# Attention gated by a feed-forward network: normalising with a shift in PSUM, and the last head pair's sums by columns of ones

## What was changed

DVE's normalisation is x * rstd + shift with the shift read from PSUM, in place of (x - mean) * rstd; NB.0 goes ahead of MO.2. The shift is computed in two instructions, the half for ScalarE first. GpSimd clears `less_max`, now one step wider, before it splits the first weights. The semaphores of the weight splits are one for each chunk, the constants have one each for eps and the identity, and `recip` and `sums_wide` are double. The last slot subtracts the maxima by one product of 256 columns for each head, ahead of the others. The last pair's sums are products with 64 columns of ones, which leave every sum on the 64 partitions that need it; slots 4 and 5 are summed by PE from `prob` and no longer added by DVE. DVE inverts 256 columns at a time and scales from the PSUM banks.

```diff
 pe:
-  "PV.7.3 PV.7.4 O.0 LL.0 O.1 O.2 O.3 O.4 LL.1 O.5 LR.0 PV.7.5 LR.1 O.6 LO.0 LO.1",
+  "PV.7.3 LL.0 PV.7.4 PV.7.5 LL.1 O.0 O.1 O.2 O.3 O.4 O.5 O.6 LO.0 LO.1",
 act:
-  "S.7.4 S.7.5 LE.0 LE.1",
+  "S.7.4 S.7.5",
 dve:
-  "MO.0 MO.1 VA.0 NA.0 MO.2 NB.0 MO.3 VA.1 NA.1 NB.1 X.0 X.1 ..."
+  "MO.0 MO.1 VA.0 NA.0 NB.0 MO.2 MO.3 VA.1 NA.1 NB.1 X.0 X.1 ..."
-  "... M.7.4 M.7.5 RR.6 LL.0 A.7.4 A.7.5 LL.1 LP LZ.0 LZ.1", "LO.0 LO.1",
+  "... M.7.4 M.7.5 RR.6 LL.0 LZ.0 LL.1 LP LZ.1", "LO.0 LO.1",
 pool:
-  "WS.1 A.0.1 ..."
+  "FH FL W1S WS.0 WS.1 A.0.1 ..."
...
-            nc.gpsimd.memset(eps_sb[:, :], EPS).then_inc(const_ready, 1)
+            nc.gpsimd.memset(eps_sb[:, :], EPS).then_inc(eps_ready, 1)
...
             nc.gpsimd.memset(ones_r[:, :].bitcast(F32), 1.0).then_inc(aux_ready, 1)
-            (first weights: high part, low part)
             for i in range(3):
                 nc.gpsimd.memset(less_max[i][:, :].bitcast(F32), 0.0).then_inc(aux_ready, 1)
...
+                    if s == NS - 1:
+                        for h in (0, 1):
+                            row = lm[lo_half(h), OWN - 2 * STEP:OWN]
+                            both = bass.AP(row.tensor, row.offset, [list(row.ap[0]), [STEP, 2], [1, 2 * STEP]])
+                            mm(pair_of(e)[:, h, 0:4 * STEP], ones_r[lo_half(h), :], both, start=True, stop=False)
...
+                        products = [(kh, qh), (kl, qh), (kh, ql)] + [(ones_r, lm)] * (s < NS - 1)
...
                 if e[0] == "LL":
-                    pe.wait_ge(summing, LAST * SUMS + (SUMS if i else SUMS_AFTER[FIRST_HALF_SLOTS - 1]))
+                    pe.wait_ge(summing, LAST * SUMS + SUMS_AFTER[FIRST_HALF_SLOTS - 1])
...
-                    for n, (h, t) in enumerate(last_columns(i)):
-                        last = mm(last_bank[i][:, n:n + 1], acc[LAST % 2][:, h, t * P:(t + 1) * P], ones[:, 0:1],
-                                  start=True, stop=True)
+                    for h in (0, 1):
+                        last = mm(last_bank[i][lo_half(h), 0:HALF], ones[:, :],
+                                  acc[LAST % 2][:, h, i * HALF:(i + 1) * HALF], start=True, stop=(i == 0))
+                    if i:
+                        pe.wait_ge(masked, PAIRS * NS)
+                        for s in range(FIRST_HALF_SLOTS, NS):
+                            for j, col in SLOTS[s][0]:
+                                for h in (0, 1):
+                                    last = mm(last_bank[i][lo_half(h), STEP * j - HALF:HALF], ones[:, :],
+                                              prob[:, (LAST * NS + s) % RING, h, col:col + queries_of(j)],
+                                              start=False, stop=(j == TILES - 1))
                     last.then_inc(last_sums, 1)
-                if e[0] == "LR": ...
...
-                nc.vector.scalar_tensor_tensor(out=shift[:, some], in0=mean_var[:, some, 0], scalar=-1.0,
-                                               in1=rstd[:, some], op0=ALU.mult, op1=ALU.mult)\
+                late, soon = (slice(i * TILES // 2 + k, i * TILES // 2 + k + EACH) for k in (EACH, 0))
+                nc.vector.scalar_tensor_tensor(out=shift[:, late], ...).then_inc(shift_ready, 1)
+                nc.vector.scalar_tensor_tensor(out=shift_ps[:, soon], ...).then_inc(shift_seen, 1)
...
-                    nc.vector.tensor_scalar(x_nat[:, t, :], x_nat[:, t, :], mean_var[:, t, 0:1], rstd[:, t:t + 1],
-                                            ALU.subtract, ALU.mult).then_inc(xn_ready, 1)
+                    nc.vector.scalar_tensor_tensor(out=x_nat[:, t, :], in0=x_nat[:, t, :], scalar=rstd[:, t:t + 1],
+                                                   in1=shift_ps[:, t:t + 1].to_broadcast([P, D]),
+                                                   op0=ALU.mult, op1=ALU.add).then_inc(xn_ready, 1)
...
-                    nc.vector.reciprocal(recip_last[:, i * QT:(i + 1) * QT], last_bank[i][:, 0:QT])\
+                    nc.vector.reciprocal(recip_last[:, i * HALF:(i + 1) * HALF], last_bank[i][:, 0:HALF])\
...
-                    nc.vector.tensor_tensor(z[:, LAST, half], z_last[:, half], last_bank[i][:, 0:HALF], ALU.mult)\
+                    nc.vector.tensor_tensor(z[:, LAST, half], last_z[i][:, 0:HALF], recip_last[:, half], ALU.mult)\
```

More of the change, by code:

```diff
@@ L166, in attention_gated_by_ffn @@
         halves_before[e] = sum(entry[other] == entry[e] for other in work[:use[e]])
+    first_of = {}
+    for e in order_pe:
+        if e[0] in ("K", "Q", "V"):
+            first_of.setdefault(("w", e[1] if e[0] == "V" else e[1] // 2), e)
+        if e[0] == "K":
+            first_of.setdefault(("x", e[2]), e)
     split_no = {e: n for n, e in enumerate([e for e in order("act") if e[0] in ("K", "Q")])}
@@ L185, in attention_gated_by_ffn @@
         q_lo = [sb(f"q_lo{i}", [P, OWN], F32R) for i in range(3)]
-        less_max = [sb(f"less_max{i}", [P, OWN], F32R) for i in range(3)]
+        less_max = [sb(f"less_max{i}", [P, OWN + STEP], F32R) for i in range(3)]
         ones_r = sb("ones_r", [P, P], F32R)
@@ L212, in attention_gated_by_ffn @@
         h_sb = [recip_wide[0], recip_wide[1], prob[:, RING - 1, 0, :], prob[:, RING - 1, 1, :]]
-        sums_wide = sb("sums_wide", [P, OWN // 2])
-        recip = sb("recip", [P, 2 * OWN // P])
+        sums_wide = [sb(f"sums_wide{i}", [P, OWN // 2]) for i in (0, 1)]
+        recip = [sb(f"recip{i}", [P, 2 * OWN // P]) for i in (0, 1)]
         gate = sb("gate", [P, OWN])
@@ L224, in attention_gated_by_ffn @@
         ident = sb("ident", [P, P])
-        ones = sb("ones", [P, 32])
+        ones = sb("ones", [P, DH])
         part_max = [sb(f"part_max{i}", [P, 2, QT]) for i in (0, 1)]
@@ L230, in attention_gated_by_ffn @@
         turned = [sb(f"turned{i}", [P, 2, QT, BLOCK]) for i in (0, 1)]
-        recip_last = sb("recip_last", [P, 2 * QT])
-        z_last = sb("z_last", [P, OWN])
+        recip_last = sb("recip_last", [P, OWN])
         warm = prob[:, 0, 0, :]
@@ L243, in attention_gated_by_ffn @@
         seen_ps = psum("seen_ps")
+        shift_ps = seen_ps[:, STEP:STEP + TILES]
         x_in = [sem(f"x_in{i}") for i in range(PARTS)]
@@ L250, in attention_gated_by_ffn @@
         shift_ready = sem("shift_ready")
+        shift_seen = sem("shift_seen")
         xn_act = sem("xn_act")
@@ L258, in attention_gated_by_ffn @@
         warm_ready = sem("warm_ready")
-        spread = sem("spread")
-        z_last_out = sem("z_last_out")
         z_last_done = sem("z_last_done")
@@ L263, in attention_gated_by_ffn @@
         last_recip = sem("last_recip")
+        eps_ready = sem("eps_ready")
+        ident_ready = sem("ident_ready")
         const_ready = sem("const_ready")
@@ L271, in attention_gated_by_ffn @@
         x_hi = sem("x_hi")
-        w_hi_done = sem("w_hi_done")
-        w_lo_done = sem("w_lo_done")
+        w_hi_done = [sem(f"w_hi_done{r}") for r in range(CHUNKS)]
+        w_lo_done = [sem(f"w_lo_done{r}") for r in range(CHUNKS)]
         w1_hi_done = sem("w1_hi_done")
@@ L326, in sums_of @@
             return first + [(last_z[1], max(STEP * j, HALF), OWN, j == TILES - 1)]
-        def last_columns(i):
-            return [(h, t) for h in (0, 1) for t in range(i * QT // 2, (i + 1) * QT // 2)]
         def bank_of(e):
@@ L378, in _ @@
                     sp.wait_ge(sums_free, p + 1)
-                    sp.dma_start(recip[:, :], sums_wide[0:P:32, :]).then_inc(sums_in, 16)
+                    sp.dma_start(recip[p % 2][:, :], sums_wide[p % 2][0:P:32, :]).then_inc(sums_in, 16)
                 if e[0] == "RB":
@@ L382, in _ @@
                     sp.wait_ge(recip_done, p + 1)
-                    sp.dma_start(recip_rows[p % 2].rearrange("h (m c) -> (h m) c", m=P // 2), recip[:, :])\
+                    sp.dma_start(recip_rows[p % 2].rearrange("h (m c) -> (h m) c", m=P // 2), recip[p % 2][:, :])\
                       .then_inc(r_out, 16)
@@ L407, in _ @@
             nc.gpsimd.affine_select(out=ident[:, :], in_=ident[:, :], compare_op=ALU.not_equal, fill=1.0,
-                                    base=0, pattern=[[-1, P]], channel_multiplier=1).then_inc(const_ready, 1)
+                                    base=0, pattern=[[-1, P]], channel_multiplier=1).then_inc(ident_ready, 1)
             nc.gpsimd.memset(ones[:, :], 1.0).then_inc(const_ready, 1)
@@ L430, in _, with split_w @@
-            pool.wait_ge(w_hi_done, 1)
-            nc.gpsimd.tensor_tensor(w_lo[:, 0, OTHERS], w_raw[:, 0, OTHERS], w_hi[:, 0, OTHERS].bitcast(F32),
-                                    ALU.subtract).then_inc(w_lo_done, 1)
-            for e in order("pool"):
+            def split_w(r):
+                pool.wait_ge(w_hi_done[r], 1)
+                cols = slice(0, 3 * CHUNK) if r else OTHERS
+                nc.gpsimd.tensor_tensor(w_lo[:, r, cols], w_raw[:, r, cols], w_hi[:, r, cols].bitcast(F32),
+                                        ALU.subtract).then_inc(w_lo_done[r], 1)
@@ new lines, in _ @@
+            for e in order("pool"):
```

(86 more changed lines are left out.)

12 lines of the change are left out of this document (removed), and 10 rows, old and new, of the table ORDER.

## The computation

```
xn = layernorm(x)                                  # over the last axis, eps 1e-5
k, q, v = W_K xn, W_Q xn, W_V xn                   # 16 heads of 64
attn = softmax(causal(k . q) / 8)
s = W_O . concat(v . attn)
g = silu(relu(xn W1 + b1) W2 + b2)                 # 128 -> 512 -> 128
out = x + s * g
```

## The kernel as it stood

| what | value |
|---|---|
| time, median of 3 runs | 156.64 us |
| span of the profiled execution, slowest core (6) | 153.8 us |
| spans of the eight cores | 151.5 to 153.8 us |
| granted TensorE clock, all cores | 0.996 to 1.000 |
| PE busy (share of the span) | 146.8 us (95%) |
| DVE busy | 107.6 us (70%) |
| ACT busy | 99.4 us (65%) |
| POOL busy | 88.4 us (58%) |
| chain that ended last | PE 91%, DMA 3%, DVE 3% |

### One profiled run, no edit

How to read it: one execution, slowest core, us unless ns; L and a number is a source line. 1 busy time by engine, 2 the same in 40 slices (tenths; PEclk the granted TensorE clock), 3 DMA queues, 4 the chain that set the end, 5 groups by cost and what they waited for, 6 DMA issues and landing times.

```text
span 153.8 us, 3323 instructions; the slowest of 8 cores (151.5 to 153.8 us)
## 1 busy us (share of the span) xinstructions
PE 146.8 (95%) x1212; PEld 105.6 (69%) x1212; DVE 107.6 (70%) x287; ACT 99.4 (65%) x191; POOL 88.4 (58%) x87
## 2 busy tenths in 40 slices
PE   6959999999999999999999999999999999999990
PEld 5558788476966857983667678894778596686560
DVE  2684788449799794898997776589786524942454
ACT  3349669896694799689356876597688798040010
POOL 4239200000199699306996798089999999997020
PEclk9999999999999999999999999999999999999999
DMA  4997000000000000000010011001000021102202
GB/s 135 220 316 253 7 0 6 2 0 0 4 0 0 0 4 0 0 4 1 1 70 6 1 38 37 0 14 58 5 0 0 5 69 44 31 10 61 75 0 68
DMA packets 5372, 5.94 MB, mean 39 GB/s; under 512 B 2412, under 2 KB 3436, under 8 KB 5356
## 3 DMA queue, kind: packets, MB, share of 16 engines
q1 hardware_dynamic: 5068, 5.47, 12.3%
q10 hardware_dynamic: 288, 0.26, 0.6%
HBM read 5.41 MB, written 0.29 MB: 37 GB/s over the span
## 4 chain that ended last, share of the span: by engine, by line
PE 91%; DMA 3%; DVE 3%; issue 0%; SPq 0%; DVEq 0%
PE pair L598 26%; PE z_ps L613 20%; PE pair L580 9%; PE pair L476 4%; PE pair L485 4%; PE pair L481 4%; PE pair L635 4%; DMA tokens<-x 3%; PE pair L545 3%; PE pair L623 3%; PE pair L546 2%; PE pair L547 2%; PE pair L567 2%; PE pair L613 2%; DVE tokens L821 2%; PE z_ps L501 1%
## 5 line engine op out<-in xcount | busy, mean ns | idle before, releaser
L453 POOL TENSOR_TENSOR acc<-acc,prob 128x768 f32<-128x768 f32 (+5 forms) x44 | 52.5, 1193 | 6.1 <-DVE prob L901 1.1
L755 ACT ACTIVATE prob<-pair 128x896 f32<-128x896 f32 (+4 forms) x48 | 37.3, 812 | 15.0 <-PE pair L598 14.7
L613 PE MATMUL z_ps<-prob,vals 128*64 128x256 f32 (+7 forms) x240 | 32.5, 406 | 0.0
L613 PEld LDWEIGHTS z_ps<-prob,vals 128*64 128x64 f32 x240 | 15.2, 136 | 15.1 <-issue 10.2
L446 POOL COPY acc<-prob 128x128 f32<-128x128 f32 x8 | 2.3, 291 | 40.3 <-DVE prob L901 31.3
L883 DVE TENSOR_REDUCE part_max<-pair 128x2 f32<-128x1024 f32 x16 | 19.4, 1223 | 7.0 <-PE pair L580 6.8
L901 DVE SCALAR_TENSOR_TENSOR prob<-prob,seen_ps 128x128 f32<-128x128 f32 (+1 forms) x56 | 15.4, 298 | 10.5 <-ACT prob L755 10.5
L876 DVE CUSTOM_DVE_ANT_0 pair<-pair,consts_sb,part_max 128x256 f32<-128x256 f32 (+1 forms) x32 | 18.4, 624 | 4.4 <-PE pair L580 4.4
L674 ACT ACTIVATE less_max<-turned 4x128 fp32r<-4x128 f32 x64 | 19.6, 306 | 1.9 <-DVE turned L956 1.0
L598 PE MATMUL pair<-q_hi,k_hi 64*128 64x448 f32 (+7 forms) x128 | 20.4, 314 | 0.0
L598 PE MATMUL pair<-less_max,ones_r 64*128 64x448 f32 (+7 forms) x128 | 20.3, 311 | 0.0
(11 more groups left out here) (103 smaller groups left out, 253.7 us busy)
## 6 DMA issues: line engine op xcount, KB each, us to landing
tokens<-recip_rows SPq DMA_DIRECT2D x14, 128.0 KB, 2.9
early<-wqkv SPq DMA_DIRECT2D x3, 384.0 KB, 8.6
wo_sb<-wo SPq DMA_DIRECT2D x1, 512.0 KB, 8.3
tokens<-x ACTq DMA_DIRECT2D x2, 128.0 KB, 3.9
tokens<-x SPq DMA_DIRECT2D x2, 128.0 KB, 3.7
early<-w SPq DMA_DIRECT2D x1, 256.0 KB, 5.1
early<-wqkv SPq DMA_DIRECT2D x1, 256.0 KB, 5.7
w_sb<-w SPq DMA_DIRECT2D x1, 256.0 KB, 7.2
```

The lines of the kernel that those rows point to most:

```text
L453: nc.gpsimd.tensor_tensor(a[:, :, q0:OWN], a[:, :, q0:OWN], prob[:, slot % RING, :, col:col + queries_of(j)], ALU.add)\
L613: last = mm(bank[lo_half(h), q0 % bank_queries(p):q0 % bank_queries(p) + q1 - q0], vals[(p // 2) % 2][:, j, (p % 2) * P + h * DH:(p % 2) * ...
L755: nc.scalar.activation(prob[:, slot % RING, :, 0:width], pair_of(e)[:, :, 0:width], ACT.Exp)\
```

## Forecast, written ahead of the run

The prediction took TensorE to bound the kernel (95% busy, chain of waits 91% PE). It summed 1.8 us at the start, 0.2 us for the last slot and 0.3 us at the end to 2.3 us, so 154.3 us, range 153.0 to 155.8.

## Measured

Run time went down by 0.8%.

The changed kernel took 153.89 us (median of 19 runs, 153.3 to 155.65 us); the kernel before took 156.59 us in the same comparison (19 runs, 154.38 to 176.33 us). The ratio is 0.992 with a 95% interval of 0.9892 to 0.9948, that is 1.2 us by 155.

A forecast was written before the change was run, and what follows sets the result against it.

The forecast's parts named there:

- the start: Clears before the weights, earlier normalise and a PSUM operand move the whole PE stream forward by 1.8 us.
- faster by over 1%: Outcome class for the whole kernel, chance 0.72; within 1% had 0.22, slower by over 1% 0.06.
- moves the whole PE stream forward: At the start, 1.8 us: contention removed, less a second shift instruction and a slightly longer normalise.
- Three edits: At the start: clears before the weights arrive, normalise ahead of the third part's moments, one operand from PSUM.
- the 2.1 us of contention: At the start, DVE's first normalisations take 2.72 us beside GpSimd's clears, 0.60 us when quiet; about 2.1 us goes.
- The last slot: Merged shift products save 0.8 us of PE work; with GpSimd saturated over the last third, 0.2 us credited.
- the end: One-column matmuls and spreads go, two GpSimd-fed sums come; PE saves near 1 us, 0.3 us gained.
- eight times 0.11 us: Last slot: one pair of small matmuls saved per head pair, some 0.11 us of pitch each, given as 0.8 us.
- The fear that GpSimd's saturation holds the new early sums: Last pair's sums wait behind slot 3 for adds ending at 138.75 us, with hardly any slack.
- The other brake: At the end, DVE's two full-width operations (0.69 us each) precede the second half's scaling, so the last product waits.
- The strongest way to no gain: GpSimd's chain holds the early sums and DVE the last scaling; the front's gain becomes waiting at the end, 156.3 us.

## Looking back

### Why the prediction was right on the time and, by the ratio, too high on the gain

**The main cause of the outcome is the start.** DVE's normalises of x no longer collide with GpSimd's clears and with its cast and subtraction of the first weights. With the start's edits alone on the kernel before, the ratio was 0.9923 (0.9883 to 0.9962); with everything but the start, 1.0025 (0.9969 to 1.0081). The forecast was 154.3 us with a range of 153.0 to 155.8; measured were 153.89 us and a ratio of 0.992 (0.9892 to 0.9948). The forecast gain was 2.3 us, or 1.5%, and "faster by over 1%" was given 0.72. By the ratio the gain is 1.2 us and within 1%; the two medians are 2.7 us apart. The time was in the range, the likeliest class was not the one that the ratio gives.

**The start, forecast at 1.8 us: the right mechanism, the wrong size.** The step that failed is that one core's stall was counted in full as what "moves the whole PE stream forward". The stall, a pair of normalises of 2.72 us instead of 0.60, was read on the slowest of eight cores. On the others the worse pair took 0.80 to 2.15 us, and the first projection started at 9.72 to 12.09 us over the cores. After, it starts at 9.80 to 10.97 us, set by when x lands (the moments begin at 3.4 to 4.3 us). The slowest start gained 1.1 us and the median of the cores 0.7 us, from 10.6 to 9.9. The time goes by the slowest core, but after the change that is another one, with another limit.

**Only a part of that stall was the clears.** The prediction names the clears of `less_max` beside the pair. The pair began at 6.48 us, the clears at 7.67; from 6.53 to 7.73 us GpSimd cast and subtracted the first weights, and that work stayed where it was. With the clears early but the normalise in its old form a pair that met the cast and the subtraction still took 1.24 us, on one core of eight.

**Where a collision was long it cost twice.** This the prediction did not see at all. With the start undone, one core's PE sat idle for 1.97 us for the transposes, and then its granted clock was 1.2 instead of 2.4 GHz for some 3.4 us. From the transposes to the first projection, at 13.42 us, it took 4.35 us; on the core on which the prediction rested, where an idle time of 1.72 us had left the clock at 1.00, it took 2.83 us, so about 1.5 us came on top. Six of 15 compared runs of the kernel before had a core with a mean clock of 0.989 and took 156.4 us in the mean, the other nine 154.8 us. With the start alone changed none of 11 had one, with the whole change none of 18, and with everything but the start seven of nine. That the kernel before comes out near 156.5 us in one run and near 154.5 us in the next goes with this.

**That the time came so near is in part luck.** The profiled execution from which the terms were read had no core at the lower clock and a slowest span of 153.8 us. The time of a compared run of the kernel before lies 1.8 to 1.9 us above its slowest span, so such an execution takes about 155.6 us (an estimate), and a core with a clock of 0.989 (spans of 154.3 to 154.8 us) goes with the 156.64 us from which the 2.3 us were taken off. The sum had no term for the clock. In means of compared runs, of two comparisons, the changed kernel's 154.0 us are 0.8 us below the runs of before without such a core and 2.4 us below those with one: the forecast 2.3 us is near the second for another reason than its own.

**Three edits were credited together with the 2.1 us of contention.** They overlap. With the clears early but the old normalise the kernel took 153.83 us; with the clears late but the new normalise 153.76 us. Without either, and only the normalise moved ahead of the moments, it took 155.22 us. With the clears late and the old normalise, all operands in SBUF, a pair that starts with the clears takes 1.75 us and ends 0.14 us behind them (1.61 us): DVE waits for the whole row of clears and does not merely go slower. With the new normalise, and the shift in PSUM, the pair takes 0.61 us in the middle of the clears. The Trainium skill says in "SBUF — State Buffer", SBUF: two separate sides, that VectorE and GpSimd take a shared pair of ports by an exclusive lock for a whole instruction, and that VectorE needs that pair only in a two-port mode or, against a GpSimd instruction that reads SBUF, with two SBUF inputs. The traces agree: 1.75 against 0.61 us for the normalise; and the small instruction that computes the shift, with two inputs in SBUF, took 0.16 us in the middle of a clear, which only writes, and 0.56 us beside the subtraction, which reads. By that the change of instruction may have been enough against the clears, and the operand in PSUM counts against the subtraction; no run took the two apart. The Trainium skill's page "VectorE: DVE Perf Modes", Why PSUM operands drop a tier, says that a PSUM operand costs the two-port mode; here, at 128 columns, the new form cost 0.01 us on a pair of 0.60.

**The last slot, credited at 0.2 us, and the end, at 0.3 us: 0.3 and 0.3 us.** They were measured on cores whose start was late enough not to meet anything else, those of the kernel with the start undone. From the first projection to the last pair's first value products they need 123.55 us (before 123.87), which the split semaphores and the doubled buffers may share with the last slot; from there to the last DVE instruction 15.31 us (before 15.61). In the prediction's working for the last slot eight times 0.11 us is 0.9 and not 0.8 us, which changes nothing in the credit. The fear that GpSimd's saturation holds the new early sums was largely empty: PE's queue waits 0.45 to 0.57 us for the last add on the eight cores of after, and the weight of that is inside the 0.3 us. But there is little margin: on the page of after (core 6) the chain that ended last runs over GpSimd for 24% of the span and over PE for 61%, where before PE had 91%. The other brake was as forecast: DVE multiplies the projections summed so far by the gate and adds x, in two full-width operations, ahead of the second half's scaling, and that keeps the last product waiting. These are the lines of core 3 of after; the product waits 0.65 us for the scaling (L943), which starts only behind the two (L950 and L952).

```profile
145.30 0.69 DVE L950 TENSOR_TENSOR sig<-pair,gate 128x512 f32<-128x512 f32 x1 [3.47 <-PE pair L648]
...
146.03 0.69 DVE L952 TENSOR_TENSOR xq_sb<-xq_sb,sig 128x512 f32<-128x512 f32 x1
146.64 0.42 DVE L943 TENSOR_TENSOR early<-pair,recip_last 128x256 f32<-128x256 f32 x1
...
147.11 0.70 PE L680 MATMUL pair<-early,wo_sb 128*128 128x256 f32 x2 [0.65 <-DVE early L943]
```

The scaling ahead of these two was not tried.

**Part of it is given back to new waits.** After the change the cores need 141.03 to 141.93 us from the first projection to the end, where with the late start they needed 140.95 to 141.18 us. On the core with 141.93 us ScalarE waits 0.63 us for the second chunk of weights, which a later start had hidden, and PE then 0.6 us for the low part of the first queries. With the eviction of these queries put ahead of ScalarE's copy of that chunk all eight cores needed 141.27 to 141.52 us, and the time stayed at 153.98 us. Two cores of the profiled run are the slowest, with 152.0 us. On one PE waits 0.72 us for GpSimd's last scaling, which the last transfer of the reciprocals holds; the other had its x late (moments at 4.26 us) and starts last. What holds the cores between (141.36 and 141.40 us) stays open.

**The strongest way to no gain** was put at 156.3 us, by waits at the end. It did not happen: the end itself became 0.3 us shorter.

### What to carry to other kernels

Read a stall on every core before you price it: with a race between an engine and arriving data each core loses another amount, and the time is the slowest core's, which after the change is another core with another limit. Where DVE meets GpSimd, look at which instruction DVE runs and where its operands lie, or move GpSimd's work into the time in which inputs are still on their way; here either was enough (153.76 and 153.83 us), and both together bought no more (153.89 us). And mind an idle PE near the start: it may cost its own length and then a stretch at half clock.

### What the runs showed of the hardware

- A pair of 128x128 float32 DVE instructions (TENSOR_SCALAR, operands in SBUF) took 0.60 us alone, 1.24 us beside a cast and a subtraction on GpSimd, and 1.75 us beside three clears of 1.61 us together; as SCALAR_TENSOR_TENSOR with the shift read from PSUM it took 0.61 us beside the same clears.
- A small SCALAR_TENSOR_TENSOR with its operands in SBUF took 0.16 us in the middle of a GpSimd clear and 0.56 us beside a GpSimd subtraction.
- DVE does not always wait for the last of a row of clears: with only the normalise moved, one core's pair took 1.24 us beside clears that took 1.76 us, both from 8.26 us on.
- A PE that had been idle for 1.97 us on one core went to a granted clock of 1.2 GHz near 10 us, about 1 us after it had taken up work again, and had 2.4 GHz back by 14 us; another core, idle for 1.72 us, kept 2.4 GHz. Compared runs of the kernel before with a core at a mean clock of 0.989 took 1.6 us more than those without (156.4 against 154.8 us), stall and lower clock together.
- A float32 reciprocal on DVE took 1.71 us for 256 columns and 3.35 us for 512, where a multiply of 256 columns took 0.42 us. At 256 columns it lay beside PE's projections, and nothing waited for it.
- A small product of PE with less_max took 273 ns with 64 columns and 287 ns with 256 in the profile, which models the ends of matmuls: by it four times the columns cost next to nothing.
